# Transformer block with attention and routed experts on one core: opening reordered, its transfers split between two queues, scratch cleared late

## The chip, the cores and the metric

The kernel runs on one core of a Trainium2 chip. The metric is device time in microseconds (us) of one execution; three runs of the kernel before gave 719.51, 715.11 and 715.64, median 715.64. A profiled execution of its own gives the trace. The core has five engines that run their own instruction lists and meet by semaphores: TensorE (PE; PEld are its weight loads), VectorE (DVE), ScalarE (ACT), GpSimd (POOL) and SyncE (SP), which here only issues transfers (SPq). Sixteen transfer engines (DMA) carry what is issued.

## What is computed

A block of eight sequences (B = 8) of 512 tokens (T) with width 128: modulation from a condition vector, causal attention with 16 heads of 8 and rotary embedding, then eight experts with two choices per token and a capacity. Cut to what matters:

```python
mod = (_silu(L0_c) @ L0_wmod).reshape(L0_c.shape[0], 6, 1, -1)
sa, ca, ga, sb, cb, gb = (mod[:, i] for i in range(6))
h = _layernorm(x) * (1 + ca) + sa
q, k, v = h @ Wq.T + bq, h @ Wk.T + bk, h @ Wv.T + bv      # split in 16 heads
q, k = rope(q), rope(k)                                    # x * cos + rot(x) * sin
att = softmax(where(causal, q @ k.T / sqrt(8), -inf))
x = x + ga * ((att @ v) @ Wo.T + bo)
h = _layernorm(x) * (1 + cb) + sb
x = x + gb * _L0_ffn_ref(h, ...)                           # top 2 of 8 experts, scatter-add, layernorm
```

## The kernel before

The attention part runs batch by batch: a loop of three turns of two bodies (batches 0 to 5), then two bodies written out (6, 7). In body i the kernel works on batch i's scores, on the projections of batch i + 2 and on the row maxima of batch i + 1. The experts follow after the loop.

q and k of a batch are kept as three bf16 parts whose sum is the f32 value, so that scores can be taken in bf16. For that a batch passes these steps. `project` (TensorE, L503) makes q and k for all heads. `rope_part` (VectorE, L1238) multiplies them by the cosine and by the sine table. `swap_halves` (SyncE, L304) sends the sine product across partitions into `turned`, four transfers. `rope_sum` (L998) adds both. `part1` and `part2` (ScalarE, L816, L820) cast, `rest1` and `part3` (L1002, L1006) subtract. `write_parts` (SyncE, L314) writes the parts to a scratch in DRAM, twelve transfers a batch, and `fill` (L328, L329) reads them back in the layout of the scores, two halves (`fill0`, `fill1`) of four transfers. In the loop GpSimd does the sums and rests; in the opening GpSimd does them for q and VectorE for k (`split_k`).

Then `max_scores` (TensorE, L525, L532) takes all scores once for their row maxima, `maxima` (VectorE, L1274) reduces them, and the maxima go by `max_out` and `max_rows` (SyncE, L336, L343) through DRAM into two extra rows of Qt. `scores` (L552) of a batch waits for these rows.

The opening does this for batches 0 and 1 and sets everything else up. SyncE's list there: 22 loads, among them the bias `bvb` broadcast to all partitions and six batches of X (L292) at its end; batch 0's swap, writes and reads; batch 1's swap; a wait for all of GpSimd's clears; `wo`; half of the clearing of `acc_scr`, the scratch where the experts' results are summed (L417); batch 1's writes; batch 0's maxima; batch 1's first reads; the other half of `acc_scr` and rows of `h2_scr` (L427, L430); and a wait until all zeros have landed, before the loop. The zeros come from `RB`, which the loop uses for other things. TensorE waits with the first projection until all weights are loaded (`w_in`). `mod_rows` (L646 on TensorE, L864 on ScalarE) makes the modulation rows `modR` in three portions in banks that the maxima need later, so the maxima wait for its last copy. After the maxima of batch 0 TensorE does four dummy sums (L671) and enters the loop. Both projections of a batch pass through one bank of results, which must be rotated before the next can be written.

## Time and profile before

| what | value |
|---|---|
| median of the runs | 715.64 us |
| profiled execution: its time, its span | 720.24 us, 718.5 us |
| mean granted TensorE clock | 0.802 |
| busy in the span: PE, DVE, ACT, POOL | 448.9, 416.4, 276.5, 378.0 us |
| batch 0's maxima start (TensorE) | 73.43 us |
| dummy sums before the loop | 94.46 us |
| SyncE's wait for the scratch's zeros | 5.2 us, until 107 us |

Times in the trace count from the start of the span. A row of the timeline gives start and length, the engine with the line of the kernel, what is written and read, and, in brackets, how long the engine stood idle before it and who released it. A row of SPq is the issue of a transfer, not its landing. Busy time says little here, since every engine waits for others in turn; the waits and the order in time tell more.

### The profile page before, as it was taken

The page shows a single profiled execution, that of the slowest core. Times are in us where ns is not written, and L with a number is a line of the kernel's source. Part 1 is how long each engine was busy: PE and PEld are TensorE (multiplying, and loading weights), DVE is VectorE, ACT ScalarE, POOL GpSimd, SP SyncE. Part 2 cuts the span into 40 slices and gives each one's busy share as a digit, 9 for nine tenths or more (in the row PEclk, how much of TensorE's full clock was granted, in tenths as well). Part 3 has the DMA queues.
Part 4 walks back from the last instruction along what each step waited for, and adds up shares of the span by engine and source line. Part 5 has one row for each costly group of instructions (what it writes and reads, how often), then busy time and mean ns, then how long its engine had stood idle before and what let it go on. Part 6 is the DMA issues. An engine that isn't in the chain of part 4 may idle for free.

```text
span 718.5 us, 12502 instructions
## 1 busy us (share of the span) xinstructions
PE 448.9 (62%) x3877; PEld 243.4 (34%) x3877; DVE 416.4 (58%) x992; ACT 276.5 (38%) x364; POOL 378.0 (53%) x517
## 2 busy tenths in 40 slices
PE   1541776988688877887789875320025999888300
PEld 1220333434334343443334332110012677566300
DVE  1432875585577876778778501467774655531177
ACT  2402045565566565766557563010000332223022
POOL 3225114457637566465854645078007577777444
PEclk9955578797989899999989889555555999999755
DMA  7472774633344435445342000401002222321273
GB/s 138 108 154 52 209 202 96 135 83 83 84 97 105 105 71 116 102 102 132 86 102 50 18 23 17 137 15 8 0 1 47 65 81 81 105 83 50 70 193 117
DMA packets 72372, 63.24 MB, mean 88 GB/s; under 512 B 14776, under 2 KB 63416, under 8 KB 72320
## 3 DMA queue, kind: packets, MB, share of 16 engines
q1 hardware_dynamic: 69248, 56.04, 33.0%
q0 software_dynamic: 3072, 6.49, 3.4%
q8 instruction: 34, 0.56, 0.4%
q14 instruction: 18, 0.15, 0.1%
HBM read 32.25 MB, written 26.06 MB: 81 GB/s over the span
## 4 chain that ended last, share of the span: by engine, by line
PE 29%; DVE 21%; DMA 13%; SPq 12%; issue 12%; POOL 7%; ACT 4%; DVEq 1%; ACTq 0%; POOLq 0%
DVE nmx L1274 5%; PE S L774 5%; PE S L596 5%; DMA turned<-rope 4%; PE S L765 4%; SPq L314 4%; PE S L552 3%; DVE rope L1452 2%; SPq L304 2%; PE S L525 2%; PE S L606 2%; ACT PT L844 2%; DMA brb<-in_br 2%; POOL rope L998 1%; SPq L417 1%
## 5 line engine op out<-in xcount | busy, mean ns | idle before, releaser
L1274 DVE TENSOR_REDUCE nmx<-S 128x2 f32<-128x768 f32 (+3 forms) x176 | 190.9, 1118 | 50.7 <-PE S L532 49.4
L844 ACT ACTIVATE PT<-S 128x1024 f32<-128x1024 f32 x160 | 159.0, 1021 | 92.5 <-PE S L552 92.5
L1016 POOL TENSOR_SCALAR_AFFINE_SELECT PT<-PT 128x256 f32<-128x256 f32 x256 | 95.8, 407 | 115.1 <-ACT PT L844 115.0
L525 PE MATMUL S<-Kt,Qt 48*128 48x128 bf16 (+3 forms) x512 | 74.0, 343 | 36.3 <-DVE nmx L1274 26.2
L596 PE MATMUL S<-PT,V 128*32 128x512 f32 (+3 forms) x1056 | 92.4, 471 | 1.5 <-POOL PT L1016 1.5
L1147 POOL DMA_INDIRECT PT<-h_scr,Qt x48 | 50.4, 1050 | 57.4 <-issue 50.2
L552 PE MATMUL S<-Qt,Kt 50*128 50x384 bf16 (+3 forms) x512 | 66.9, 329 | 20.2 <-DVE nmx L1274 9.7
L1157 POOL DMA_INDIRECT acc_scr<-PT,Qt x48 | 49.2, 1026 | 19.2 <-issue 13.1
L532 PE MATMUL S<-masks 64*128 64x128 bf16 (+2 forms) x704 | 58.2, 247 | 0.2 <-issue 0.2
L998 POOL TENSOR_TENSOR rope<-rope,turned 128x512 f32<-128x512 f32 x14 | 17.5, 1265 | 74.0 <-DMA turned<-rope 74.0
L946 ACT ACTIVATE PT<-S,Qt 128x768 f32<-128x768 f32 x32 | 28.8, 901 | 69.7 <-PE S L765 69.7
L525 PEld LDWEIGHTS S<-Kt,Qt 48*128 48x128 bf16 x512 | 22.7, 103 | 84.1 <-DVE nmx L1274 46.6
L774 PE MATMUL S<-V,PT 128*128 128x128 f32 x384 | 47.1, 285 | 2.5 <-ACT PT L946 2.5
L774 PEld LDWEIGHTS S<-V,PT 128*128 128x128 f32 x384 | 46.2, 201 | 3.8 <-issue 2.2
L596 PEld LDWEIGHTS S<-PT,V 128*32 128x32 f32 x1056 | 28.8, 115 | 51.7 <-issue 46.5
L765 PE MATMUL S<-PT,V 128*128 128x384 f32 x128 | 46.0, 498 | 0.0
L532 PEld LDWEIGHTS S<-masks 64*128 64x128 bf16 x704 | 38.2, 106 | 20.1 <-issue 8.3
L939 ACT ACTIVATE PT<-S 128x768 f32<-128x768 f32 x8 | 6.5, 808 | 76.3 <-PE S L754 76.3
L1526 DVE TENSOR_TENSOR PT<-S,V 128x384 f32<-128x384 f32 x16 | 8.9, 558 | 43.1 <-PE S L774 43.1
L503 PE MATMUL S<-hT,wqk 128*128 128x512 f32 x32 | 22.4, 787 | 16.7 <-DMA brb<-in_br 9.1
L552 PEld LDWEIGHTS S<-Qt,Kt 50*128 50x128 bf16 x512 | 19.5, 99 | 35.5 <-DVE nmx L1274 16.3
L1494 DVE TENSOR_SCALAR_CACHE_REDUCE rope<-S,cst 128x256 f32<-128x256 f32 x48 | 22.9, 479 | 13.9 <-PE S L745 13.7
(183 smaller groups left out, 697.0 us busy)
## 6 DMA issues: line engine op xcount, KB each, us to landing
qk_scr<-parts SPq DMA_DIRECT2D x32, 192.0 KB, 2.8
Qt<-qk_scr SPq DMA_DIRECT2D x32, 192.0 KB, 4.3
Kt<-qk_scr SPq DMA_DIRECT2D x32, 192.0 KB, 4.5
turned<-rope SPq DMA_DIRECT2D x32, 128.0 KB, 2.4
qk_scr<-parts SPq DMA_DIRECT2D x32, 128.0 KB, 2.8
acc_scr<-RB SPq DMA_DIRECT2D x8, 512.0 KB, 6.1
V<-in_w SPq DMA_DIRECT2D x16, 256.0 KB, 3.3
RB<-rden_scr SPq DMA_DIRECT2D x72, 32.0 KB
```

The source lines that it names most:

```text
L525: pe.matmul(bank[:, e * w:e * w + w], Qt[rows, par, j, P * qt:P * qt + P], Kt[rows, par, j, 0:w], start=(e == 0), stop=False, skip_group_c ...
L532: mm = pe.matmul(o, halves[rows, half, :], causal[rows, 0:n].unsqueeze(1).to_broadcast([64, heads, n]), start=False, stop=(half == 1), ski ...
L552: mm = pe.matmul(bank[:, col:col + KT_N[kt]], Kt[rows, par, j, P * kt:P * kt + P], Qt[rows, par, j, P * kt:T], start=True, stop=True)
L596: mm = pe.matmul(misc[32 * q:32 * q + 32, P * kt:T], V[:, par, kt * H + h, :], PT[:, (h // 2) % 4, h % 2, KT_COL[kt]:KT_COL[kt] + KT_N[kt] ...
L765: mm = pe.matmul(S[:, 4 + 2 * (j % 2) + k, 0:CAP // 2], w1[:, par, P * j:P * j + P], xT[:, par, CAP // 2 * k:CAP // 2 * (k + 1)], start=Tr ...
L774: mm = pe.matmul(S[:, n // 3, P * (n % 3):P * (n % 3) + P], hTe[:, j, P * n:P * n + P], w2[:, par, j, :], start=(j == 0), stop=(j == FJ - 1))
L844: act.activation(o, banks, ACT.Exp, scale=SCALE).then_inc(s["score_free"], 1)
L946: act.activation(hTe[:, j, :].rearrange("p (k n) -> p k n", k=2), S[:, bank:bank + 2, 0:CAP // 2], ACT.Gelu, bias=b1c[:, bass.ds(FJ * e + ...
L1016: pool.affine_select(out=blocks, in_=blocks, compare_op=ALU.is_ge, fill=0.0, base=0, pattern=[[0, 2], [1, P]], channel_multiplier=-1).then ...
L1147: pool.indirect_dma_start(xin[:, par, n, :], None, h2_scr, rows, bounds_check=NROWS - 1, oob_is_err=True)\
L1157: pool.indirect_dma_start(acc_scr, rows, yw[:, par, P * n:P * n + P], None, bounds_check=2 * NROWS - 1, oob_is_err=True).then_inc(s[f"adde ...
L1274: dve.tensor_reduce(o, S[:, 2 * slot:2 * slot + 2, 0:heads * w].rearrange("p h (e n) -> p h e n", e=heads), axis=AX_X, op=ALU.max, negate= ...
```

## The change

- **Clears.** The zeros come from a tile of their own, `zero` (128 x 136), and are written in body 6 (four transfers: the first half of `acc_scr`) and body 7 (seven: its second half and the rows of `h2_scr`), at the place in SyncE's list where earlier bodies have `write_parts`. SyncE's wait for them before the loop is gone; GpSimd's, before the experts' first gather, is as before.
- **Loads.** The constants are split into the identity (first), the rotary tables, and the rest; the modulation weights into two halves. A new semaphore `table_in` covers q's and k's weights, their bias and the tables; the first projection waits for it alone. The other weights (`w_in`) are waited for before `project_v`, and the later half of the modulation weights (`rows_in`) before `mod_rows`.
- **First split.** Batch 0's sums, rests and last parts run on VectorE for q and k (`split_first`), the casts stay on ScalarE. The statistics of batches 2 to 7 move behind all rotations. q's and k's projections use a bank each.
- **Two queues.** ScalarE issues two of batch 0's four swaps, six of its twelve writes and four of its eight reads.
- **Order.** Batch 1's swap is issued ahead of batch 0's reads, its writes ahead of `wo`, its first reads ahead of batch 0's maxima. V is cleared ahead of the first norm. GpSimd's clears run in one piece, ahead of batch 1's sums, which GpSimd does for q and k. ScalarE's casts of batch 1 stand behind `modR` 1 and around `modR` 2.

The diff, cut to its core:

```diff
             sp.dma_start(Xt[:, 1], x_rows[:, 0]).then_inc(s["x0_in"], 16)
             sp.dma_start(sct[:, :], d["cT"]).then_inc(s["first_in"], 16)
-            sp.dma_start(wmod, d["wmod"]).then_inc(s["first_in"], 16)
-            sp.dma_start(cst[:, TABLES:], d["cst"][:, TABLES:]).then_inc(s["first_in"], 16)
+            sp.dma_start(cst[:, TABLES:TABLES + P], d["cst"][:, TABLES:TABLES + P]).then_inc(s["first_in"], 16)
+            sp.dma_start(wmod[:, 0:3 * D], d["wmod"][:, 0:3 * D]).then_inc(s["first_in"], 16)
+            sp.dma_start(wqk[:, :, :], d["wq4"][:, 0:4:2, :]).then_inc(s["table_in"], 16)
+            sp.dma_start(bq4[:, :], d["bq4"]).then_inc(s["table_in"], 16)
+            sp.dma_start(cst[:, 0:TABLES], d["cst"][:, 0:TABLES]).then_inc(s["table_in"], 16)
             sp.dma_start(Xt[:, 2], x_rows[:, 1]).then_inc(s["x1_in"], 16)
-            sp.dma_start(cst[:, 0:TABLES], d["cst"][:, 0:TABLES]).then_inc(s["w_in"], 16)
...
+            sp.dma_start(wmod[:, 3 * D:6 * D], d["wmod"][:, 3 * D:6 * D]).then_inc(s["rows_in"], 16)
+            sp.dma_start(cst[:, TABLES + P:], d["cst"][:, TABLES + P:]).then_inc(s["w_in"], 16)
...
                     write_parts(i + 2, par, 1)
+                elif m:
+                    clear_sums(0)
+                else:
+                    clear_sums(1)
+                    clear_rows()
...
-            swap_halves(0)
+            swap_halves(0, (0, 1))
             for k in range(2):
-                write_parts(0, 0, k)
+                write_parts(0, 0, k, (0,))
+            swap_halves(1)
             sp.wait_ge(s["rows_cleared"], 1)
-            fill(0, 0, 0, None)
-            fill(0, 0, 1, None)
-            swap_halves(1)
+            fill(0, 0, 0, None, (0,))
+            fill(0, 0, 1, None, (0,))
+            for k in range(2):
+                write_parts(1, 1, k)
             sp.wait_ge(s["cleared"], NCLEAR)
...
-            clear_sums(0)
-            for k in range(2):
-                write_parts(1, 1, k)
+            fill(1, 1, 0, None)
             max_out(0, 0)
             max_rows(0, 0, 0)
-            fill(1, 1, 0, None)
-            clear_sums(1)
...
-            sp.wait_ge(s["scratch_zero"], 16 * NSCRATCH)
...
             turn_x(0)
-            pe.wait_ge(s["w_in"], 16 * NW)
+            pe.wait_ge(s["table_in"], 48)
...
+            def write_parts(b, par, t, hh):
+                act.wait_ge(s["parts_sb"], 2 * b + t + 1)
+                act.nop(nofuse=True)
...
+                    act.dma_start(qk_scr[par, t, hh, first:first + n].rearrange("s r t -> r s t"), src).then_inc(s["parts_out"], 16)
...
+            def split_first():
+
+                dve.wait_ge(s["swapped"], 64)
+                for t in range(2):
+                    dve.tensor_tensor(rope[:, 2 * t, :], rope[:, 2 * t, :], turned[:, t, :], ALU.add).then_inc(s["ropesum"], 1)
+                for t in range(2):
+                    dve.wait_ge(s["part1"], t + 1)
+                    dve.tensor_tensor(rope[:, 2 * t + 1, :], rope[:, 2 * t, :], parts[:, t, 0, :], ALU.subtract).then_inc(s["r1_sb"], 1)
+                for t in range(2):
+                    dve.wait_ge(s["part2"], t + 1)
+                    dve.tensor_tensor(parts[:, t, 2, :], rope[:, 2 * t + 1, :], parts[:, t, 1, :], ALU.subtract).then_inc(s["parts_sb"], 1)
```

VectorE in the opening, before, from the rotation of batch 0 (L1238) to that of batch 1; L1246, L1251 and L1255 are k's sum, rest and last part, L1217 and L1221 statistics:

```order
L1238 SCALAR_TENSOR_TENSOR rope<-S,bq,cst 128x512 x4
L1217 BN_STATS aT<-X 128x6 x4
L1221 BN_AGGR mvA<-aT 128x2 x4
L1246 TENSOR_TENSOR rope<-rope,turned 128x512
L1251 TENSOR_TENSOR rope<-rope,parts 128x512
L1217 BN_STATS aT<-X 128x6 x4
L1221 BN_AGGR mvA<-aT 128x2 x4
L1255 TENSOR_TENSOR parts<-rope,parts 128x512
L1238 SCALAR_TENSOR_TENSOR rope<-S,bq,cst 128x512 x2
```

The same place now; L1281, L1284 and L1287 are sum, rest and last part of q and of k:

```order
L1274 SCALAR_TENSOR_TENSOR rope<-S,bq,cst 128x512 x4
L1281 TENSOR_TENSOR rope<-rope,turned 128x512 x2
L1284 TENSOR_TENSOR rope<-rope,parts 128x512 x2
L1287 TENSOR_TENSOR parts<-rope,parts 128x512 x2
L1274 SCALAR_TENSOR_TENSOR rope<-S,bq,cst 128x512 x4
```

The split is whole on VectorE, and the statistics stand behind the last of these rows.

ScalarE in the opening, before, from the first turned input on; L816 and L820 are the casts, L864 the copies of `modR`, L878 clears V:

```order
L808 ACTIVATE hT<-S,modT 128x512
L802 ACTIVATE xn<-X,nmA,rsA 128x128 x4
L878 ACTIVATE V<-cst 128x4096
L816 ACTIVATE parts<-rope 128x512 x2
L808 ACTIVATE hT<-S,modT 128x512
L820 ACTIVATE parts<-rope 128x512 x2
L864 ACTIVATE modR<-S 128x3x128 x3
L816 ACTIVATE parts<-rope 128x512 x2
L820 ACTIVATE parts<-rope 128x512 x2
L864 ACTIVATE modR<-S 128x3x128 x3
```

Now, from the second turned input on, with ScalarE's own transfers among its instructions:

```order
L817 ACTIVATE hT<-S,modT 128x512
L885 DMA turned<-rope 32x2x512 x2
L873 ACTIVATE modR<-S 128x3x128 x3
L825 ACTIVATE parts<-rope 128x512 x2
L829 ACTIVATE parts<-rope 128x512 x2
L894 DMA qk_scr<-parts 64x3x512
L894 DMA qk_scr<-parts 64x2x512
L894 DMA qk_scr<-parts 64x512
```

Behind these stand three more of L894 for k, the second copies of `modR`, four reads into Qt and Kt, and then batch 1's casts around the last copies of `modR`.

SyncE before, from the last reads of batch 0 to the first writes of batch 1:

```order
L328 DMA Qt<-qk_scr 48x2048
L329 DMA Kt<-qk_scr 48x2048
L304 DMA turned<-rope 32x2x512 x4
L410 DMA wo<-in_woT 8x2x128 x8
L417 DMA acc_scr<-RB 128x8x128 x4
L314 DMA qk_scr<-parts 64x3x512
```

SyncE now, from its last writes of batch 0 to its first reads of batch 0:

```order
L316 DMA qk_scr<-parts 64x2x512
L316 DMA qk_scr<-parts 64x512
L306 DMA turned<-rope 32x2x512 x4
L330 DMA Qt<-qk_scr 48x2048
L331 DMA Kt<-qk_scr 48x2048
```

Batch 1's swap has moved ahead of the reads of batch 0, and `wo` and the zeros no longer stand ahead of batch 1's writes.

## Rows read from the trace of the kernel before

**Rows 1.** The page, 40 slices of 18 us: granted TensorE clock in tenths.
```profile
PEclk9955578797989899999989889555555999999755
```

**Rows 2.** Timeline, end of the opening: start us, us, engine, line, operation, [idle before <-releaser].
```profile
72.61 3.93 SPq L417 DMA_DIRECT2D acc_scr<-RB  x4
...
73.43 0.61 PE L525 MATMUL S<-Kt,Qt 48*128 48x512 bf16 x2 [1.03 <-ACT modR L864]
...
76.65 11.38 SPq L314 DMA_DIRECT2D qk_scr<-parts  x12
...
94.46 1.94 PE L671 MATMUL S<-PT,V 128*32 128x512 f32 x8 [2.36 <-DVE nmx L1274]
...
96.80 0.62 PE L552 MATMUL S<-Qt,Kt 50*128 50x512 bf16 x2
```

**Rows 3.** Waits, 0 to 100 us: us in total, times, longest.
```profile
POOL rope L998 <- DMA turned<-rope: 27.1, 2, 19.8
...
PE S L646 <- ACT modR L864: 20.9, 1, 20.9
```

**Rows 4.** Timeline of the opening, batch 0.
```profile
9.58 11.18 SPq L292 DMA_DIRECT2D X<-in_x  x6
...
11.00 0.78 ACT L808 ACTIVATE hT<-S,modT 128x512 f32<-128x512 f32 x1 [1.72 <-PE S L495]
...
20.02 2.08 PE L503 MATMUL S<-hT,wqk 128*128 128x512 f32 x2 [9.12 <-DMA brb<-in_br]
...
31.74 1.26 POOL L998 TENSOR_TENSOR rope<-rope,turned 128x512 f32<-128x512 f32 x1 [7.26 <-DMA turned<-rope]
33.03 0.63 ACT L816 ACTIVATE parts<-rope 128x512 bf16<-128x512 f32 x1 [3.37 <-POOL rope L998]
33.10 0.69 DVE L1246 TENSOR_TENSOR rope<-rope,turned 128x512 f32<-128x512 f32 x1 [4.72 <-POOL rope L998]
...
37.02 7.85 SPq L314 DMA_DIRECT2D qk_scr<-parts  x12
```

**Rows 5.** Chain that ended last, in time order: start us, us, what.
```profile
29.26 2.35 DMA turned<-rope
...
44.25 2.41 DMA qk_scr<-parts
...
113.00 4.35 DMA turned<-rope
```

**Rows 6.** Windows: length, busy PE, PEld, DVE, ACT, POOL; clock, DMA share, GB/s.
```profile
2.00:8.00 6.00, 0.00 (x0) 0.00 (x0) 1.45 (x10) 0.56 (x3) 4.10 (x5) 1.00 0.91 275
...
12.00:16.00 4.00, 0.00 (x0) 0.00 (x0) 0.00 (x0) 0.00 (x0) 0.00 (x0) 1.00 0.98 30
...
39.00:46.00 7.00, 4.77 (x12) 2.89 (x13) 4.40 (x20) 0.00 (x0) 1.33 (x2) 0.50 0.88 200
48.00:59.00 11.00, 0.62 (x2) 0.00 (x0) 0.00 (x0) 0.00 (x0) 0.00 (x0) 0.65 1.03 183
```

**Rows 7.** Groups by line, 73 to 96 us: busy us, mean ns | idle.
```profile
L1274 DVE TENSOR_REDUCE nmx<-S 128x2 f32<-128x1024 f32 (+3 forms) x19 | 19.8, 1118 | 3.4 <-PE S L532 3.4
```

**Rows 8.** Issues on SyncE's queue: start us, us, line, transfer.
```profile
110.97 2.63 SPq L304 DMA_DIRECT2D turned<-rope  x4
...
385.50 3.87 SPq L369 DMA_DIRECT2D RB<-rden_scr  x8
394.83 0.31 SPq L336 DMA_DIRECT2D m_scr<-mrow  x1
```

**Rows 9.** Timeline, body 0, VectorE: batch 2's second rotation.
```profile
107.38 1.40 DVE L1238 SCALAR_TENSOR_TENSOR rope<-S,bq,cst 128x512 f32<-128x512 f32 x2
```

**Rows 10.** Windows by body, cut at the projections: columns as in rows 6.
```profile
102.90:152.00 49.10, 39.96 (x393) 19.48 (x389) 31.16 (x43) 27.81 (x36) 26.54 (x45) 0.83 0.45 96
...
290.20:331.10 40.90, 33.16 (x389) 15.91 (x389) 32.71 (x43) 27.67 (x36) 26.06 (x44) 1.00 0.44 102
```

**Rows 11.** DMA issues, 75.0 to 75.3 us: transfer, count, KB each, us to landing.
```profile
acc_scr<-RB SPq DMA_DIRECT2D x2, 512.0 KB, 6.3
```

More of the change, by code:

```diff
@@ L315, in write_parts, with fill @@
                             .then_inc(s["parts_out"], 16)
-            def fill(b, par, hf, after):
+            def fill(b, par, hf, after, heads=range(2)):
                 wait("parts_out", 192 * (b + 1))
@@ L323, in fill @@
                     wait(f"fill{hf}", 64 * b)
-                for hh in range(2):
+                for hh in heads:
                     js = slice(4 * hf, 4 * hf + 4)
@@ L888, in _ @@
                 for k in range(2):
-                    step(1, k)
+                    step(0, k)
+            for k in range(2):
+                write_parts(0, 0, k, 1)
             mod_rows(1)
+            act.wait_ge(s["parts_out"], 192)
+            act.wait_ge(s["rows_cleared"], 1)
+            act.nop(nofuse=True)
+            fill_first(0, 1)
+            fill_first(1, 1)
+            for k in range(2):
+                part1(1, k)
             mod_rows(2)
+            for k in range(2):
+                part2(1, k)
             max_rows(0, 0)
@@ L1071, in _ @@
             clear(h2[:, :, :])
+            clear(PT[:, 2:, :, :], 1.0)
             pool.sem_inc(s["h2_out"], 16)
-            rope_sum(1, 0)
-            clear(PT[:, 2:, :, :], 1.0)
-            rest1(1, 0)
-            part3(1, 0)
+            for step in (rope_sum, rest1, part3):
+                for k in range(2):
+                    step(1, k)
             rstd_first(2, 2, NB)
```

122 lines of the change are left out of this document (60 added, 62 removed).

## Prediction

> **What bounds the kernel now.** I read the clock line of the page first [rows 1]: TensorE has its full clock (2.4 GHz) for two slices of 18 us, then about half (1.2 GHz), and rises again only with the eight-batch loop, in the sixth. The opening is a string of waits. TensorE's dummy sums (L671), which open the loop, start at 94.46 us [rows 2]; everything before them is setup and the row maxima of batch 0.
>
> The waits of the first 100 us [rows 3] name three links. GpSimd waits 27.1 us in two pieces for `turned`, the swapped halves of the rotary embedding (19.8 the longer, batch 1). TensorE waits 20.9 us for ScalarE's copy of `modR`, which stands in ScalarE's row behind the splitting of batch 1. In time order [rows 4]: the first turned input hT is done at 11.78, but the projection starts at 20.02, held 9.12 us by the last small load; the swap lands at 31.6 [rows 5]; the split runs from 31.74 to 37.02, twelve writes go out in 7.85 us and the last lands at 46.66 [rows 5]. The reads back and batch 1's swap fill the transfer engines from 48 to 59 [rows 6]. Batch 1's split then releases `modR`, and the maxima start at 73.43 [rows 2]. From there VectorE sets the pace: 19 reductions take 19.8 us [rows 7]. So I look for what moves 73.43, what moves the stretch from there to 94.46, and what SyncE's late arrival in the loop costs.
>
> **The change, part by part.**
>
> *Loads by need.* The projection now waits for 48 of `table_in`. Ahead of that stand 1.16 MB; from 2 to 8 us the engines moved 6 x 275 = 1.65 MB [rows 6], so they are there by 8, and the projection follows hT at 11.8, 8.2 us earlier. With a bank each the two projections end at 11.8 + 2 x 2.08 = 16.0 [rows 4], and q and k are rotated before 18.
>
> *First swap, half from ScalarE.* ScalarE's half goes out by 20. SyncE's half can't: the six loads of X keep SyncE until 9.58 + 11.18 = 20.76 [rows 4], and those bytes are all still loaded. The cause is the stretch 12 to 16, 30 GB/s at a share of 0.98 [rows 6], where the broadcast bias is read; SyncE's two swaps lie behind the last bytes of X. Lower bound 20.8 + 1.3 of issue + 2.4 of landing = 24.5; upper bound 28, if the queue drains as after 20 us. I take 26, against 31.6: 5.6 us earlier, of the 8.2 and more that the loads gave.
>
> *Split without GpSimd.* Six VectorE operations of 0.69 and four ScalarE casts of 0.63 [rows 4]: for q alone 3 x 0.69 + 2 x 0.63 = 3.3, with k's interleaved 3.7 until the first write. Before, 37.02 - 31.74 = 5.3. Writes start at 29.7.
>
> *Writes from two queues.* Twelve of them, 1.57 MB, took 37.02 to 46.66 = 9.6 us. If the second queue halves the issue, 3.9 + 2.4 = 6.3; if it does nothing, 9.6. But at 39 to 46 the engines are already busy at 0.88 with 200 GB/s [rows 6], so the rate can rise by 1/0.88 at most: 1.57/0.227 = 6.9 plus 1.2 until the first byte, and something for the swap behind: 8.5. They have landed at 38.2, 8.5 us earlier than before.
> The Trainium skill (DMA: Bandwidth & Descriptors, Issuing engines are not separate DMA queues) says that transfers started by several engines run on the same 16 transfer engines and that only the starting time on the sequencer is saved. By that alone the stretch would stay at 8 to 9 us; a full halving would make the sum 2 us better. The share of 0.88 agrees with it.
>
> *Batch 1's swap ahead of the reads.* It goes into SyncE's queue at about 33 to 36. Before, reads and swap (2.1 MB) ran at 183 GB/s [rows 6]. Now the first half of Qt and Kt needs the swap (0.52), SyncE's first pair (0.39) and ScalarE's share meanwhile (0.79): 1.7/0.183 = 9.3 us after 38.2, about 48. The swap has landed after 1.05/0.183 = 5.7, at 44. GpSimd's two sums (1.26 each) end at 46.6, then a cast (0.63) and the last copies of `modR`, about 1: 48.2. Both meet at 48, so the maxima start there instead of 73.43: **25.4 us**. Bounds: 45 if the swap moves beside the writes, 52 if nothing in the writes is gained and SyncE's half of the first swap comes at its upper bound.
>
> *Moved under cover.* V's clearing runs while ScalarE waits for the first loads. GpSimd's longest clear stood between batch 1's sum and its rest; now all of them follow the second batch's statistics, in the stretch where GpSimd waits for the swap [rows 3]. Twelve issues on ScalarE, 12 x 7.85/12 = 7.9 us at SyncE's price [rows 4], lie where ScalarE waited for the same swap; behind its new waits (for rotation, parts and their landing) stand `modR` 1 and batch 1's casts, neither due before 44. The statistics of batches 2 to 7 now follow all rotations on VectorE, which has nothing else from 33 until the maxima at 48. All cost nothing; the worst without cover is ScalarE's issues, 7.9 us less what the two queues save (3.9): 4.
>
> *The stretch to the loop.* The maxima are paced by VectorE, which the change leaves alone: 94.46 - 73.43 = 21.0 us. But behind batch 1's split, two sums, two rests and the rest of its casts after 44, its writes start at 50 and take 7.85 to 11.38 us [rows 2, 4]; then come 8 loads of wo and 4 reads, twelve issues at 0.31 to 0.65 [rows 4, 8]: 61.6 to 69.2. The maxima's rows of the first half, ready after 11 of the 19 reductions and a turn through TensorE and ScalarE (48 + 21.0 x 11/19 + 2 = 62), go out behind these. Two landings of 2.4 [rows 5] later they are back, at 67 to 74; the first scores want them 96.80 - 73.43 = 23.4 us after the maxima's start [rows 2], at 71.4. I take 69, since nothing but these reads is in the queue. Cost 0, upper bound 2.6.
>
> *Clears out of the opening.* SyncE enters the loop only after its wait for the clears, and swaps batch 2 at 110.97 [rows 8]; that batch's rotation was done at 107.38 + 1.40 = 108.78 [rows 9]. The swap then takes 4.35 us after its last issue, where with nothing ahead of it 2.35 are enough [rows 5]. Without both, GpSimd waits 2.2 + 2.0 = 4.2 us less in body 0. That body lasts 49.1 us at a mean clock of 0.83, a later one 40.9 at 1.00 [rows 10]. I take **3 us**; bounds 0 and 8.2.
>
> *Clears in the last batches.* In batch 6 four of them follow the row at 385.50 + 3.87 = 389.4 [rows 8]. Four in the opening took 3.93 to issue, and the later ones landed 6.3 after their issue [rows 2, 11]: 10.2 at most, until 399.6. Behind them waits the maxima's write, at 394.83 before; it slips by up to 4.8 us. Batch 7 wants it at about 407: a projection of the loop stands at 331.1 [rows 10], 6.1 us after its body's first scores as in body 0 (102.90 - 96.80), and two bodies of 40.9 follow. In batch 7 seven issues with 2.7 MB take 10.2 x 2.7/2.1 = 13, in a body where SyncE has only the last write of h2 behind them. Cost 0, upper bound 4.8. Their new wait (for h2_out at 112) asks for a write of batch 5, long landed; behind it stands only that row.
>
> **Sum.** 25.4 + 3 = 28.4 us. The profiled execution is 720.24 us (span 718.5), 4.6 above the median of the runs; 720.24 - 28.4 = 691.8 for it, and **687 us** beside the median of 715.64.
>
> **Rivals.**
> - *Maxima's rows come late.* The 12 writes, the wo loads and the reads of batch 1 push the row read behind 71.4. For: the writes took 11.38 once, and the row's write lies behind 0.8 MB of reads, another 4 us at 183 GB/s. Against: they took 11.38 behind 2 MB of clears. Price 2.6 to 2.6 + 4, middle 4: 691.
> - *The first body gains more.* If body 0 runs like the body of 40.9, 8.2 us come off instead of 3, and if the next one, which follows it in its rhythm, gives as much, 14 in all: 676. For: body 0 has its low clock right after the stall for `turned`. Against: the next body has no late SyncE to lose.
> - *First reads later.* SyncE's half of the first swap lands after 28 and the writes gain nothing: maxima at 54, 693.
> - *Half clock in the loop.* With TensorE idle from 35 to 48 the bodies could run at the lower level longer: if three later bodies go from 40.9 to 49.1, 25 us are lost: 712. Against: before, TensorE came out of an idle stretch as long, and the clock rose with the loop [rows 1].
> - *The clears hold batch 7* (slower). The maxima's write of batch 7 stands behind 2.1 MB of zeros. At the 30 GB/s of [rows 6] these would take 70 us, 389.4 to 459, so that batch 7 starts 52 us late: 687 + 52 = 739. It costs all that the change gives when they take 17.6 + 28.4 = 46 us, at 46 GB/s. Against: the same transfers in the opening landed within 10.2 us, over 200 GB/s.
>
> **Chances.** Forecast 0.60, late rows 0.14, larger gain 0.12, later reads 0.06, half clock 0.05, clears 0.03. The range reaches from the larger gain to the later reads with the late rows on top: 676 to 699. Faster by over 1% (about what a measurement of this kernel can tell from no change) 0.93: the first four and a little of the fifth; same 0.04; slower 0.03.
>
> **What would show it.** Right: the projection near 12, swap landed near 26, twelve writes landed near 38, first maxima near 48, dummy sums near 69, and batch 2's swap within 14.5 us of them. Wrong: a projection still waiting for loads; a TensorE wait for the maxima's rows before the first scores; a long row of SyncE before batch 7's first scores. A first maxima time beyond 54, or bodies at half clock, would break the sum.

## The result and the profile after

The changed kernel takes 685.73 us in the median of four runs (684.22 to 695.57), the kernel before, run beside it, 717.41 (715.11 to 719.51). The ratio is 0.955, with a 95% interval of 0.950 to 0.960: faster by 4.5%. The profiled execution took 685.15 us with a span of 683.4, against 720.24 and 718.5: 35.1 us less.

The forecast was 687.0 (676 to 699), which is 28.4 us less; 31.7 less came between the medians, and 35.1 between the profiled executions. Against the execution that the sum was made for it is less near: 720.24 - 28.4 = 691.8 was forecast there, and 685.15 came, 6.7 lower. That 687.0 lies so close to the measured median is in part luck: it was set beside a median of 715.64 for the kernel before, and the profile that the sum was read from lay 4.6 above that. An execution more than 1.5% above the fastest of its kernel counts as slow and stays out of the ratios, and the profile with all zeros ahead of the loop, further down, is of a slow one.

The clock line of the page, which answers to [rows 1]:

```profile
PEclk9755899997999989997899786555556999999755
```

TensorE's half-clock stretch ahead of the loop is now two slices of 17 us, 34 to 68 us, with a lower one of 0.7 ahead of it; before, it was three of 18, from 36 to 90.

The opening of the changed kernel in the timeline, all engines, in order of time; it answers to [rows 2, 4]:

```profile
10.02 10.91 SPq L294 DMA_DIRECT2D X<-in_x  x6
11.26 3.69 PE L509 MATMUL S<-hT,wqk 128*128 128x512 f32 x4 [1.03 <-ACT hT L817]
16.48 1.47 ACTq L885 DMA_DIRECT2D turned<-rope  x2
21.05 1.86 SPq L306 DMA_DIRECT2D turned<-rope  x2
28.22 1.29 DVE L1281 TENSOR_TENSOR rope<-rope,turned 128x512 f32<-128x512 f32 x2 [11.83 <-DMA turned<-rope]
31.76 4.71 SPq L316 DMA_DIRECT2D qk_scr<-parts  x6
31.77 5.42 ACTq L894 DMA_DIRECT2D qk_scr<-parts  x6
36.64 3.08 SPq L306 DMA_DIRECT2D turned<-rope  x4
40.14 0.35 SPq L330 DMA_DIRECT2D Qt<-qk_scr  x1
42.20 2.49 POOL L1037 TENSOR_TENSOR rope<-rope,turned 128x512 f32<-128x512 f32 x2 [21.13 <-DMA turned<-rope]
45.26 0.92 ACT L873 ACTIVATE modR<-S 128x256 f32<-128x256 f32 x3
46.72 0.61 PE L531 MATMUL S<-Kt,Qt 48*128 48x512 bf16 x2 [5.24 <-DMA Kt<-qk_scr]
...
67.74 1.93 PE L680 MATMUL S<-PT,V 128*32 128x512 f32 x8 [2.36 <-DVE nmx L1306]
...
70.08 0.62 PE L558 MATMUL S<-Qt,Kt 50*128 50x512 bf16 x2
```

The projection follows hT at once. ScalarE has its half of the swap out at 16.5 to 18, SyncE's half goes out behind the last X, and VectorE is released by the swap at 28.2. The writes leave by both queues from 31.8, and the first read goes out when they have landed, at 40.1. GpSimd is released by batch 1's swap at 42.2, while the reads are on their way, and the maxima start at 46.72, held by a read of Kt and no longer by `modR` (its last copies end at 46.2). From there to the dummy sums it takes 67.74 - 46.72 = 21.0 us, as before. The first scores, at 70.08, show no wait.

Two windows of 4 us, columns as in [rows 6]:

```profile
36.00:40.00 4.00, 1.45 (x4) 0.84 (x4) 3.68 (x28) 1.26 (x3) 0.00 (x0) 0.50 0.90 278
40.00:44.00 4.00, 1.48 (x3) 0.33 (x1) 3.53 (x22) 0.50 (x1) 1.79 (x2) 0.74 0.90 220
```

The writes' landing, with batch 1's swap beside it, and the reads go on at 278 and 220 GB/s with a share of 0.90; before, the writes ran at 200, and the reads with the swap at 183 [rows 6].

Body 0 in windows of 4 us, cut at the same distances from the dummy sums. First the kernel before, from 20 us behind them:

```profile
114.46:118.46 4.00, 0.77 (x14) 0.13 (x4) 0.88 (x2) 0.00 (x0) 0.97 (x1) 1.00 0.34 71
118.46:122.46 4.00, 2.42 (x15) 1.77 (x16) 2.48 (x3) 3.08 (x4) 4.00 (x7) 0.64 0.21 48
122.46:126.46 4.00, 4.00 (x33) 2.81 (x32) 2.98 (x4) 2.17 (x3) 4.00 (x8) 0.50 0.17 30
126.46:130.46 4.00, 4.00 (x28) 1.71 (x32) 2.11 (x5) 2.04 (x2) 2.04 (x5) 0.50 0.63 144
130.46:134.46 4.00, 4.00 (x50) 1.92 (x44) 2.18 (x2) 1.24 (x2) 3.90 (x7) 0.66 0.81 186
```

Then the changed kernel in the same place:

```profile
87.74:91.74 4.00, 3.07 (x40) 1.87 (x32) 2.96 (x5) 3.05 (x4) 4.00 (x7) 1.00 0.16 45
```

Before, TensorE was busy for 0.77 of the first 4 us, and in the next four windows the granted clock stood at 0.64, 0.50, 0.50 and 0.66. Now TensorE is busy for 3.07 in that place and the clock stays at 1.00, there and for the rest of the body.

Before, TensorE stood still for two things in turn. First it waited 3.78 us for VectorE's maxima, and VectorE stood ahead of these at the reciprocal of the softmax denominators, waiting 4.80 us for `den`, in which these come back from DRAM. Then it waited 1.04 us for ScalarE, whose next piece of `PT` (the exponentials of the scores) stands behind a cast of GpSimd's sum of batch 2. The kernel before:

```profile
117.58 0.55 DVE L1298 RECIPROCAL rden<-den 128x64 f32<-128x64 f32 x1 [4.80 <-DMA den<-den_scr]
119.00 0.34 PE L525 MATMUL S<-Kt,Qt 48*128 48x384 bf16 x2 [3.78 <-DVE nmx L1274]
```

The reciprocal in the changed kernel:

```profile
86.91 0.55 DVE L1330 RECIPROCAL rden<-den 128x64 f32<-128x64 f32 x1 [0.85 <-DMA den<-den_scr]
```

`turned` and `den` are both SyncE's transfers; counted from the dummy sums, it issued them 1.96 and 3.11 us later before than now. GpSimd's sum before and after, with the wait for `turned` in brackets:

```profile
117.49 2.48 POOL L998 TENSOR_TENSOR rope<-rope,turned 128x512 f32<-128x512 f32 x2 [10.22 <-DMA turned<-rope]
```

```profile
86.80 2.50 POOL L1037 TENSOR_TENSOR rope<-rope,turned 128x512 f32<-128x512 f32 x2 [6.24 <-DMA turned<-rope]
```

The wait is 6.24 instead of 10.22 us. Body 0 of the changed kernel, cut at the projections (to be read beside [rows 10]):

```profile
76.17:116.60 40.43, 33.10 (x393) 15.92 (x389) 32.21 (x43) 27.29 (x36) 25.47 (x44) 1.00 0.37 83
```

Body 0 takes 40.43 instead of 49.02 us. Bodies 1 to 4 together take 179.2 us in both profiles, and from body 5's projection to the end it is 387.6 (683.4 - 295.8) against 387.5. So the 35.1 us stand in two places: **26.7** in the opening (94.46 to 67.74) and **8.6** in body 0.

The cleared scratch in the last batches, timeline of the changed kernel (issues), and the scores of batch 7 that wait for a row of maxima:

```profile
356.38 3.94 SPq L408 DMA_DIRECT2D acc_scr<-zero  x4
...
362.06 0.32 SPq L338 DMA_DIRECT2D m_scr<-mrow  x1
...
389.41 0.61 PE L558 MATMUL S<-Qt,Kt 50*128 50x512 bf16 x6 [2.12 <-DMA Qt<-m_scr]
...
398.17 2.67 SPq L419 DMA_DIRECT2D h_scr<-zero  x2
...
413.25 0.37 SPq L376 DMA_DIRECT2D h_scr<-h  x1
```

The row behind body 6's zeros, for the first half of batch 7, goes out at 362.06. Before, less the 35.1 us, it went at 394.83 - 35.1 = 359.7 [rows 8]; so it slipped by 2.3 us, and no score waits for it. The scores at 389.41 wait 2.12 us for the second half's row, which goes out ahead of body 7's zeros. The kernel before waits longer at the same place:

```profile
422.95 0.70 PE L552 MATMUL S<-Qt,Kt 50*128 50x512 bf16 x6 [2.73 <-DMA Qt<-m_scr]
```

In batch 7 the zeros are out by 400.8, and the next issue is due at 413.25. They cost nothing.

### The profile page after: what moved, and what is told of

Read it like the earlier page. It is cut to its first block, busy times and chain, and to the rows that moved or that the text cites. A ratio compares the mean times of both kernels' runs of the same rounds, so it can differ in the third digit from the quotient of the medians.

```text
span 683.4 us, 12506 instructions
## 1 busy us (share of the span) xinstructions
PE 438.0 (64%) x3877; PEld 237.4 (35%) x3877; DVE 418.2 (61%) x992; ACT 276.9 (41%) x364; POOL 377.1 (55%) x518
## 4 chain that ended last, share of the span: by engine, by line
PE 33%; DVE 26%; issue 13%; DMA 10%; SPq 7%; POOL 5%; ACT 4%; ACTq 1%; DVEq 1%; POOLq 0%
DVE nmx L1306 10%; PE S L602 6%; PE S L783 5%; DMA turned<-rope 4%; PE S L774 4%; PE S L558 3%; PE S L531 2%; DVE rope L1483 2%; PE S L612 2%; SPq L306 2%; SPq L294 2%; PE S L538 1%; PE S L754 1%; PE S L514 1%; ACT PT L853 1%
## 5 line engine op out<-in xcount | busy, mean ns | idle before, releaser
L558 PE MATMUL S<-Qt,Kt 50*128 50x384 bf16 (+3 forms) x512 | 66.0, 325 | 20.4 <-DVE nmx L1306 10.4
L1274 DVE SCALAR_TENSOR_TENSOR rope<-S,bq,cst 128x512 f32<-128x512 f32 x32 | 22.4, 744 | 11.6 <-PE S L509 11.3
```

What stands on the lines that cost most here:

```text
L558: mm = pe.matmul(bank[:, col:col + KT_N[kt]], Kt[rows, par, j, P * kt:P * kt + P], Qt[rows, par, j, P * kt:T], start=True, stop=True)
```

## Experiments

Line numbers differ by a few between kernels. "The maxima" and "the dummy sums" are the starts of these on TensorE. The opening is compared place by place in single profiles. Four kernels with the same opening have the maxima at 46.60, 46.72, 46.84 and 48.13, so a difference under 1.5 us there tells little by itself. Whole times are given where several runs were made.

**What the opening's 26.7 us are made of**

*First projection waiting for all small loads again.*

```diff
             pe.wait_ge(s["table_in"], 48)
+            pe.wait_ge(s["w_in"], 16 * NW)
```

> The changed kernel with one wait back: the first projection waits for all small loads, as in the kernel before. Theory (SyncE's loads of X, until 20.9 us, hide most of what the early projection gives): the projection moves from 11.3 to about 20 us, but the first swap's landing only from 28.1 to 30 to 31.5, and the dummy sums from 67.7 to 70 to 71. Rival (the early projection is worth its own 8 to 9 us): the swap lands at 36 or later and the dummy sums come at 75 or later.

```profile
19.79 3.36 PE L509 MATMUL S<-hT,wqk 128*128 128x512 f32 x4 [9.64 <-DMA brb<-in_br]
24.77 1.36 SPq L306 DMA_DIRECT2D turned<-rope  x2
28.93 1.29 DVE L1282 TENSOR_TENSOR rope<-rope,turned 128x512 f32<-128x512 f32 x2 [4.25 <-DMA turned<-rope]
47.34 0.61 PE L531 MATMUL S<-Kt,Qt 48*128 48x512 bf16 x2 [5.04 <-DMA Kt<-qk_scr]
```

The projection is 8.5 us later, held by the bias again, but the swap has landed at 28.9 instead of 28.2, the maxima start 0.6 later, and the dummy sums come at 68.36. The theory holds, and more strongly than it was put (30 to 31.5 and 70 to 71 were expected): of the loads by need alone almost nothing is left. SyncE issues X until 21.0 either way. Its half of the swap goes out at 24.77 here instead of 21.05, but VectorE starts 4.2 us later instead of 7.2: early, the two transfers lie behind X's bytes in the queues (with X moved behind them, in the next experiment, it is 4.3).

*X for batches 2 to 7 behind SyncE's half of the first swap*, the other side of the same thing.

```diff
-            for b in range(2, NB):                   # among the loads
-                sp.dma_start(Xt[:, b + 1], x_rows[:, b]).then_inc(s["x_in"], 16)
...
             swap_halves(0, (0, 1))
+            for b in range(2, NB):
+                sp.dma_start(Xt[:, b + 1], x_rows[:, b]).then_inc(s["x_in"], 16)
```

Two sets of runs were made; the rows are from the second.

> The changed kernel with the six loads of X for batches 2 to 7 issued behind batch 0's swap instead of ahead of it. Theory (SyncE's half of the first swap is held by these loads, which the broadcast bias holds): the swap has landed at 20 to 21 instead of 28.1, the writes start near 24, the maxima near 39.5 instead of 46.7, and the time is 677 to 680. Rival (the transfer engines are the limit, and the loads only move into the way of the writes): the maxima start at 44 or later and the time is 683 to 687.

> The changed kernel with the loads of X for batches 2 to 7 behind SyncE's half of the first swap, taken again in more rounds: in its first profile the dummy sums came at 61.5 us instead of 67.7, but bodies 1 to 4 took 184.3 us together instead of 179.2. Theory (the opening's 6.2 us are real and the loop's length varies from run to run): 679 to 682 us, about 0.945 of the kernel before. Rival (an earlier opening is given back in the loop, as the bodies then stand against transfers and clock otherwise): 684 to 688, no different from the changed kernel's 685.7.

```profile
17.96 3.70 SPq L421 DMA_DIRECT2D X<-in_x  x6
20.85 1.29 DVE L1281 TENSOR_TENSOR rope<-rope,turned 128x512 f32<-128x512 f32 x2 [4.38 <-DMA turned<-rope]
...
60.25 1.94 PE L680 MATMUL S<-PT,V 128*32 128x512 f32 x8 [2.36 <-DVE nmx L1306]
```

The swap has landed 7.4 us earlier than in the changed kernel, and the dummy sums come 7.5 us earlier (6.4 and 6.2 earlier in the first profile, at 21.85 and 61.54). The maxima start at 39.22 and 40.51, so in the opening the theory holds and its rival, 44 or later, falls. X had taken what the loads gave. X itself is issued in 3.70 and 4.69 us here, where it took 10.91 right behind the slow biases. The whole time is less clear: 686.04 in the first set (675.76 to 689.33) and 682.84 in the second (674.28 to 687.32), a ratio of 0.958 (0.952 to 0.965) to the kernel before, which can't be told from the 0.955 of the changed kernel. Bodies 1 to 4 took 184.4 us in the first profile and 177.2 in the second, of the same kernel. Whether the 7 us last is open: the loop's own spread is as large.

*X and the two broadcast biases behind the swap.*

```diff
-            sp.dma_start(bvb[:, :, :], d["bv"]...).then_inc(s["w_in"], 16)     # among the loads
-            sp.dma_start(brb[:, :], d["br"]...).then_inc(s["w_in"], 16)
...
             swap_halves(0, (0, 1))
+            # bvb, brb, then X of batches 2 to 7
```

> As the run before, and the two bias loads that are spread over all partitions (the stretch of 30 to 34 GB/s at a share of 0.98 to 1.04, 12 to 16 us) go behind the first swap as well. Theory (these slow loads hold the transfer engines while q and k are rotated, and the first swap lies behind them): the first swap lands at 19.5 to 20.5 instead of 21.8, the maxima start at 38.5 to 40, the dummy sums come at 59.5 to 61, and the time is 1 to 2 us under the run before. Rival (the slow loads then hold the writes of batch 0): the swap lands as early, but the maxima start at 42 or later.

```profile
19.19 10.51 SPq L421 DMA_DIRECT2D X<-in_x  x6
21.25 1.29 DVE L1281 TENSOR_TENSOR rope<-rope,turned 128x512 f32<-128x512 f32 x2 [4.78 <-DMA turned<-rope]
...
44.65 0.61 PE L531 MATMUL S<-Kt,Qt 48*128 48x512 bf16 x2 [10.83 <-DMA Kt<-qk_scr]
```

The theory falls, the rival holds. The swap lands no earlier without the biases ahead of it (21.25, beside 20.85 and 21.85 with them), so they alone had not held it. Behind the swap they do harm: X, again right behind them, takes 10.51 us to issue, until 29.70, the first write goes out at 29.81 instead of 24.39 and 25.39, and the maxima start at 44.65, 5.4 and 4.1 us later than in the two profiles with X alone moved. So X is slow to issue where it follows the biases directly (10.5 to 12.2 us in all kernels with that order) and fast where they went out long before (3.70 and 4.69). The time was 686.74 (685.04 to 694.62), ratio 0.965 (0.957 to 0.973).

*All of batch 0's transfers from SyncE.*

```diff
-            swap_halves(0, (0, 1))
+            swap_halves(0)
...
-                write_parts(0, 0, k, (0,))
+                write_parts(0, 0, k)
...
-            fill(0, 0, 0, None, (0,))
-            fill(0, 0, 1, None, (0,))
+            fill(0, 0, 0, None)
+            fill(0, 0, 1, None)
```

and ScalarE's twelve issues taken out (two of the swap, six writes, four reads).

> The changed kernel with all of batch 0's swaps, writes and reads issued by SyncE again. The prediction gave the two queues 1 us on the writes (8.5 instead of 9.6), since the engines were nearly full. Theory (only the time to issue is saved): the writes take 9.3 to 9.8 us from the first issue to the last landing instead of 8.3, the reads go out behind batch 1's four swaps, and the maxima start at 49 to 51 instead of 46.7. Rival (two queues move data faster): writes 12 us or more, maxima beyond 52.

```profile
32.00 7.84 SPq L316 DMA_DIRECT2D qk_scr<-parts  x12
...
49.80 0.61 PE L531 MATMUL S<-Kt,Qt 48*128 48x512 bf16 x2 [11.02 <-DMA Kt<-qk_scr]
```

The swap lands only 0.2 us later. The writes take 7.84 us to issue instead of 5.42. The last goes out at 39.23, and with the 2.4 us that such a write takes to land it is there at 41.6, 9.6 us behind the first issue, as the theory has it. Batch 1's swap keeps SyncE until 42.58, so the first read goes out at 42.68 instead of 40.14, and the maxima start 3.1 us later; the rival's 12 us and 52 fall. The dummy sums came at 70.83.

*q of batch 0 split by GpSimd.*

```diff
             for step in (rope_sum, rest1, part3):
+                step(0, 0)                           # GpSimd: q of batch 0
...
-                for t in range(2):                   # VectorE, split_first
+                for t in (1,):
...
```

> The changed kernel with one of the two halves of batch 0's split (q) given back to GpSimd, three operations of it, k on VectorE. Theory (GpSimd's operations take about 1.26 us against 0.69 on VectorE, and both share what comes behind): the first split takes 5.0 to 5.5 us instead of 3.5 from the swap's landing to the last cast, and the maxima start 1.5 to 2 us later, at 48.2 to 48.7. Rival (the two queues' writes hide it): the maxima start within 0.7 us of 46.7.

```profile
48.39 0.61 PE L531 MATMUL S<-Kt,Qt 48*128 48x512 bf16 x2 [4.55 <-DMA Kt<-qk_scr]
```

Three waits, not shown here, make each of VectorE's steps for k follow GpSimd's for q, as in the kernel before, and they are part of the price. From the swap to the first write at 33.97 it takes 5.25 us instead of 3.5, and the maxima start 1.67 later. The theory holds.

*Batch 1's swap behind the reads.*

```diff
-            swap_halves(1)
             sp.wait_ge(s["rows_cleared"], 1)
             fill(0, 0, 0, None, (0,))
             fill(0, 0, 1, None, (0,))
+            swap_halves(1)
```

> The changed kernel with batch 1's swap put behind SyncE's two pairs of reads of batch 0 again, as in the kernel before; all else stays. In the changed kernel the swap lands at 42.2, beside the writes, the reads end by 46.7 and the maxima start there, with modR's copies done at about 46. Theory (the swap ahead costs the reads nothing and frees the split of batch 1 and modR early): the reads end at about the same time or up to 0.5 us sooner, the swap lands at 47 to 49, modR's copies end at 51 to 53, and the maxima start at 51 to 53, held by ScalarE's copy of modR. Rival (the swap takes transfer time from the reads, so the order is about neutral): the reads end at 44 to 45 and the maxima start by 48.

```profile
52.88 2.48 POOL L1037 TENSOR_TENSOR rope<-rope,turned 128x512 f32<-128x512 f32 x2 [31.81 <-DMA turned<-rope]
...
56.90 0.61 PE L531 MATMUL S<-Kt,Qt 48*128 48x512 bf16 x2 [14.96 <-ACT modR L873]
```

Batch 1's swap among the DMA issues (count, KB each, median us from issue to landing), in the changed kernel and in the experiment:

```profile
turned<-rope SPq DMA_DIRECT2D x4, 128.0 KB, 3.0
```

```profile
turned<-rope SPq DMA_DIRECT2D x4, 128.0 KB, 8.6
```

The order of these four transfers is worth 10.2 us, twice what was expected. The swap lands 8.6 us after its issue instead of 3.0, the split of batch 1 starts 10.7 us later, and `modR` with it. The reads are no faster for it (4.8 to 7.7 us from issue to landing against 4.8 to 7.0): ahead of them the swap goes out beside the last writes, while SyncE would only wait for these to land (here from 37.26 to 40.21). The rival falls.

*The same in the kernel before: two lines moved, nothing else.*

```diff
             for k in range(2):
                 write_parts(0, 0, k)
+            swap_halves(1)
             sp.wait_ge(s["rows_cleared"], 1)
             fill(0, 0, 0, None)
             fill(0, 0, 1, None)
-            swap_halves(1)
...
             clear(h2[:, :, :])
+            clear(PT[:, 2:, :, :], 1.0)
             pool.sem_inc(s["h2_out"], 16)
             rope_sum(1, 0)
-            clear(PT[:, 2:, :, :], 1.0)
             rest1(1, 0)
```

> The kernel before with two lines moved and nothing else: batch 1's swap ahead of the reads of batch 0, and GpSimd's longest clear (4.36 us) ahead of batch 1's sum. Theory (in the changed kernel the swap's place alone was worth 10 us of the maxima's start, and the clear stood on the chain to modR): the projection stays at 20, batch 1's swap lands at 50 to 52 instead of 60, and the maxima start at 58 to 61 us instead of 73.4, the dummy sums at 79 to 82; but SyncE's twelve transfers of zeros now lie in front of the loop, so that body 0 takes 50 us or more and the whole gains only 5 to 10 us. Rival for the opening (the reads slip by what the swap gains): maxima at 66 to 70. Rival for the loop (the zeros are hidden): the whole gains 12 us or more.

```profile
59.02 0.61 PE L525 MATMUL S<-Kt,Qt 48*128 48x512 bf16 x2 [1.03 <-ACT modR L864]
...
102.50 2.48 POOL L998 TENSOR_TENSOR rope<-rope,turned 128x512 f32<-128x512 f32 x2 [9.63 <-DMA turned<-rope]
```

The maxima start at 59.02 instead of 73.43 [rows 2]: in the kernel before, the order of four transfers and of one clear of 4.36 us alone is worth 14.4 us, where the whole change gives 26.7. Of the loop the expectation missed: body 0 took 45.7 us, not 50 or more, GpSimd's wait for `turned` there is 9.63 us, and the time was 703.06 (696.80 to 715.27), ratio 0.980 (0.969 to 0.991), about 14 us less, where 5 to 10 had been expected. That is the time of the loop's rival, but not for its reason: the zeros are not hidden, as body 0 is 5.3 us longer than in the changed kernel.

**What the late SyncE costs in body 0**

*The kernel before with the clears late, and nothing else.*

```diff
-            clear_sums(0)                            # opening: both halves, the rows, the wait
...
-            sp.wait_ge(s["scratch_zero"], 16 * NSCRATCH)
...
                     write_parts(i + 2, par, 1)
+                elif m:
+                    clear_sums(0)
+                else:
+                    clear_sums(1)
+                    clear_rows()
...
```

> The kernel before with one part of the change alone: the zeros from a tile of their own, in bodies 6 and 7, and no wait ahead of the loop. Maxima still start at 73.4 us and the dummy sums at 94.5. Theory (late SyncE): body 0 takes 40 to 42 us instead of 49.1, the time is 707 to 710, against some 717. Rival (chance): body 0 keeps 45 to 49 us and the time is 713 to 718.

```profile
102.65:143.11 40.46, 33.12 (x393) 15.95 (x389) 32.22 (x43) 27.29 (x36) 25.47 (x44) 1.00 0.38 83
```

Body 0 takes 40.46 us at full clock, as in the changed kernel, though the opening is that of before. The time is 709.67 (706.70 to 724.95) against 716.60, ratio 0.992 (0.987 to 0.997); the profile is 8.5 us shorter. So the clears give the 8.6 us of body 0 without any other part of the change.

*The changed kernel with the second half of the clears and the wait ahead of the loop.*

```diff
             max_rows(0, 0, 0)
+            clear_sums(1)
+            clear_rows()
+            sp.wait_ge(s["scratch_zero"], 16 * 7)
             with sp.Fori(0, 3) as it:
...
```

> The changed kernel with the second half of the zeros (seven transfers, 2.7 MB) and a wait for them put back in front of the loop; the first half stays in body 6. The opening up to the dummy sums should stay at 67.7 us, and SyncE should enter the loop some 12 us after them, as before the change. Theory (a late SyncE makes body 0 long: its swap goes out late and lands late, TensorE stalls and its clock falls): body 0, from the projection of batch 2 to that of batch 3, takes 47 to 50 us instead of 40.4, and the time is 692 to 696. Rival (the low clock of body 0 was chance, and the late swap costs only the 4.2 us of the prediction or less): body 0 takes 41 to 44.5 us, the time 686 to 690.

```profile
90.35 2.48 POOL L1036 TENSOR_TENSOR rope<-rope,turned 128x512 f32<-128x512 f32 x2 [8.38 <-DMA turned<-rope]
```

Body 0 took 42.9 us, not the 47 to 50 of the theory; that speaks for the rival, the wait alone. The time was 693.17 (688.53 to 697.76), ratio 0.968 (0.958 to 0.977), in the theory's range; but of the 10.4 us by which this profile is longer than the changed kernel's only 2.5 are body 0's, 1.4 lie in the opening (dummy sums at 69.16), and the rest comes later.

*With all eleven transfers there.*

```diff
             max_rows(0, 0, 0)
+            clear_sums(0)
+            clear_sums(1)
+            clear_rows()
+            sp.wait_ge(s["scratch_zero"], 16 * 11)
             with sp.Fori(0, 3) as it:
...
```

> The changed kernel with all eleven transfers of zeros (2.7 MB) and SyncE's wait for them put back, directly ahead of the loop; the last batches then clear nothing. With seven of the eleven there, the dummy sums came at 69.16 us, batch 2's swap 15.9 us behind them, GpSimd waited 8.4 us for the swapped halves (6.2 in the changed kernel, 10.2 in the kernel before), and body 0 took 42.9 us (40.4 and 49.0). Theory (what SyncE's lateness costs grows faster than the lateness itself, since a TensorE wait beyond some length lets the granted clock fall): SyncE comes another 3 to 4 us later, GpSimd waits 10 us or more, TensorE stands still about 3 us in the second ten microseconds of the body, the granted clock falls to 0.5 to 0.65 for several 4-us windows behind it, and body 0 takes 47 us or more. Rival (only the wait itself counts): body 0 takes 42.9 plus 2 to 3.5 = 45 to 46.4 us and the clock stays above 0.85 in nearly all windows. Against the kernel before the theory expects 0.97 to 0.98.

```profile
91.87:95.87 4.00, 0.00 (x0) 0.00 (x0) 0.00 (x0) 0.00 (x0) 0.00 (x0) 0.51 0.71 156
95.87:99.87 4.00, 1.35 (x9) 0.55 (x9) 3.35 (x4) 2.10 (x4) 3.67 (x6) 0.50 0.08 22
```

GpSimd's sum in the timeline of the same kernel:

```profile
96.20 2.48 POOL L1035 TENSOR_TENSOR rope<-rope,turned 128x512 f32<-128x512 f32 x2 [15.53 <-DMA turned<-rope]
```

SyncE came 8.7 us late into its swap, 7.3 later than with seven transfers, where another 3 to 4 were reckoned with. TensorE is busy for 2.1 of the 12 us from 87.87 to 99.87, the clock is at half from 92 to 108, and body 0 takes 52.0 us. The maxima and the dummy sums (46.84, 67.87) are those of the changed kernel; all that is lost is lost from here on. The time was 705.14, between 693.87 and 711.41, against 714.98 of before: much of the gain is gone with the zeros in front of the loop, but the runs lie too far apart to say what share.

*SyncE late with hardly a byte in the queues.*

```diff
             max_rows(0, 0, 0)
+            for n in range(44):
+                sp.dma_start(spare[:, 16 * n:16 * n + 16], d["cst"][0:1, 16 * n:16 * n + 16]).then_inc(s["spare"], 16)
             with sp.Fori(0, 3) as it:
...
```

> The changed kernel with 44 loads of one row of 64 bytes into a spare tile ahead of the loop, some 15 us of SyncE's issuing with hardly any bytes; the zeros stay in the last batches. So SyncE comes late into body 0 as it did in the kernel before, but nothing else lies in the queues. In the changed kernel batch 2's swap starts 14.55 us behind the dummy sums and body 0 takes 40.4 us; call the lateness L, by how much more than 14.55 the swap takes. So far: L = 1.35 gave body 0 2.5 us more (zeros ahead of the loop), L = 1.96 gave 8.6 more (the kernel before), L = 8.7 gave 11.6 more (all zeros ahead of the loop). Theory (what costs is the lateness and the granted clock that falls with the TensorE wait it makes, not the zeros' bytes): with L between 2 and 5 body 0 takes 47 to 51 us, with the granted clock at 0.5 to 0.7 for three or more 4-us windows. Rival (the bytes in the queues stretched the body): body 0 takes 40.4 + L or less and the clock stays above 0.85. With L under 1.5 nothing is told apart.

```profile
89.43 2.48 POOL L1041 TENSOR_TENSOR rope<-rope,turned 128x512 f32<-128x512 f32 x2 [7.46 <-DMA turned<-rope]
```

L came out as 84.02 - 67.62 - 14.55 = 1.85, just under the 2 from which the theory's figure was to hold, and GpSimd waits only 1.2 us more than in the changed kernel, VectorE 2.9 more for `den`. Body 0 takes 42.6, about 40.4 + L, which is the rival's figure; the clock dips to 0.80 and 0.78, below the rival's bound. Besides, the clock rose some 4 us later at the loop's start in this execution (0.50, 0.50, 0.84 in the first three windows behind the dummy sums, against 0.50, 0.87, 1.00), and the kernel with one queue, where it did the same, has a body 0 of 42.6 without any more waiting. So this run leaves the two open. The time was 694.01 (689.19 to 701.32), ratio 0.973 (0.965 to 0.980).

The table puts the runs in a row by two waits in body 0, GpSimd's for `turned` and VectorE's for `den`. In the changed kernel they are 6.24 and 0.85 us, and within 0.04 and 0.2 of that in eight others, whose body 0 takes 40.4 to 41.4 us but for the one with a single queue:

| kernel | `turned`: wait longer by, us | `den`: wait longer by, us | body 0, us | longer by | granted clock in the 4-us windows behind the stall |
|---|---|---|---|---|---|
| changed | 0 | 0 | 40.4 | 0 | 1.00 |
| one queue | 0 | 0.1 | 42.6 | 2.2 | 1.00 (late to rise) |
| SyncE late, no zeros | 1.2 | 2.9 | 42.6 | 2.2 | 0.80, 0.78 (late to rise) |
| seven transfers of zeros ahead of the loop | 2.1 | 2.9 | 42.9 | 2.5 | 0.57 |
| before, two lines moved | 3.4 | 3.4 | 45.7 | 5.3 | 0.68, 0.89 |
| before | 4.0 | 4.0 | 49.0 | 8.6 | 0.64, 0.50, 0.50, 0.66 |
| all zeros ahead of the loop | 9.3 | 9.3 | 52.0 | 11.6 | 0.51, 0.50, 0.50, 0.50, 0.86 |

In the two rows with waits 1.2 to 2.9 us longer the body grows by no more than the longer wait. From 3.4 on it grows by 2 to 5 us more than the waits, and the granted clock stays below full, down to its half (1.2 of 2.4 GHz), for two to five of these windows. Each row is one execution, and the kernel with one queue, where the clock rose late, takes 2.2 us more without either wait; so of these excesses only the 4.6 us of the kernel before stand clear of that. The zeros add to the wait through the swap's landing as well: from the swap's issue to GpSimd's sum it takes 4.5 us in the changed kernel and 6.5 in the kernel before.

## Why the prediction was right, and where it was not

**Projection, first swap, split, writes.** Projection forecast near 12, came at 11.26. Swap forecast 26, landed 28.2: its upper bound, 28, was the right one. That X holds it was seen, and the experiments show it (7.4 us with X behind the swap, and only 0.6 lost with the old wait). The split took 3.5 us (forecast 3.7), the writes 8.3 (31.8 to 40.1; forecast 8.5). The reason given for the 8.5, that the rate can rise by 1/0.88 at most, to 227 GB/s, does not hold: in the busiest window the engines carried 278 at a share of 0.90. It was near for the stretch, since the mean of 32 to 40 is (191 + 278)/2 = 235. With one queue the writes take 2.4 us longer to issue and the maxima come 3.1 later; a halving of the transfers themselves appears nowhere.

The Trainium skill (DMA: Bandwidth & Descriptors, Issuing engines are not separate DMA queues) says, as the prediction weighed, that a second issuing engine saves only the time to issue. The 2.4 us agree with that.

**Reads, a term that was mis-sized.** "1.7/0.183 = 9.3 us after 38.2, about 48": the swap and the reads were summed as one load at the rate of before. The reads took 46.7 - 40.1 = 6.6, since batch 1's swap went out at 36.6, beside the writes, and the engines carried 220 GB/s. The bound "45 if the swap moves beside the writes" named this. 2.7 us won here and 2.2 lost at the first swap nearly cancel, which is luck, and so the maxima came at 46.72, close to 48, and the step gave 26.7 instead of 25.4. The prediction gave the new order no price of its own; by the runs it is the largest single part, 10.2 us in the changed kernel, and 14.4 together with the clear in the old one. Taken back one at a time, the early projection, the second queue, VectorE's split and the swap's place cost 0.6 + 3.1 + 1.7 + 10.2 = 15.6 us, the first of them within the spread of the openings; the rest of the 26.7, the clear's share among it, was not taken apart.

**Maxima to the loop, and the clears in the last batches.** 21.02 us, as forecast from VectorE's pace; no wait for the maxima's rows (the read went out at 66.6, the scores started 23.4 us behind the maxima). The zeros in batches 6 and 7 are hidden; the first half's row slipped by 2.3 us, inside the upper bound of 4.8. The rivals of late rows and of held batches fall; so does the one of half clock in the later bodies (179.2 in both).

**Clears out of the opening: the step that failed.** "I take 3 us; bounds 0 and 8.2"; body 0 gave 8.6, above its upper bound. GpSimd's wait was well read: 2.2 us for SyncE's lateness and 2.0 for the landing, 4.2 together; measured 1.96 (the swap starts 14.55 instead of 16.51 us after the dummy sums) and 2.01, 4.0 together. It was then discounted to 3, as if a part of it were covered, where 4.6 us should have been added: behind this stall the granted clock fell, and the body ran at or near half clock for most of 16 us. The path was also wider than the prediction has it: TensorE's longest wait there ended with VectorE, whose wait for `den` became 4.0 us shorter by the same change. The rows for this stood in [rows 10] (49.10 us at 0.83 beside 40.90 at 1.00), and the rival "the first body gains more" named the cause, with 0.12. Its first half came true in full (8.2 for 8.6); its second, that the next body gains as much, did not: body 1 took 47.4 against 50.1, but bodies 1 to 4 together the same.

What decides between 2.1 us more of wait, behind which the clock came back within one window, and 4.0, behind which it did not, isn't shown; nor is it shown that the clock alone makes the excess, since no run held the clock while the swap was late.

## What to carry to other kernels

Look for a queue that only waits while transfers land, and put there what a later step needs: one swap moved ahead of reads that had to wait anyway gave 10 us, more than a second queue (3), a faster engine for the split (1.7) and an early projection (0.6) together. Before a load is waited for less, look at what lies ahead of the next transfer: as long as X lay ahead of the swap, the early projection bought next to nothing (0.6). When an engine comes late, follow its whole list: SyncE's lateness reached TensorE by `den` as well as by `turned`. Look at a stall of TensorE in a dense loop twice, once for the wait (4.0 us here) and once for the time below full clock behind it (the other 4.6, as far as the clock makes them), and read the second from the granted clock of the windows behind a stall that the profile already has.

## What was not expected of the hardware

The price of a late transfer is not proportional: 2.1 us more of GpSimd's wait went with 2.5 us more of body 0, 4.0 with 8.6, and 9.3 with only 11.6, each in one execution. And the same kernel's loop differs by 7 us between two executions (bodies 1 to 4 took 184.4 and 177.2 us with X late), which hides an opening that is 6 to 7 us shorter; single bodies behind the first run from 40.5 to 51.7 us over all kernels.

The Trainium skill (TensorE: Matmul & The Clock Gate, Part 1: The HAM clock gate) says that the watch over TensorE's activity runs free of the kernel, so that the same kernel can meet it otherwise in each run; the two profiles fit that, but do not show it to be the cause: body 2 took 41.0 us at a mean clock of 0.99 in one and 46.1 at 0.93 in the other, body 1 46.9 at 0.90 and 49.1 at 0.83.
